# Where the rounding of three feed-forward weights stands in the steps of a gated cross-attention layer

## The chip, the cores and the metric

The kernel runs on one core of one Trainium2 chip. The metric is device time in microseconds (us) of one execution; less is better.

## The reference, cut to what matters

```python
# x, ctx: (16, 64, 256) f32; 8 heads of 8 channels, softmax over 256 positions
x = x + tanh(g_xattn) * xattn(layernorm(x), ctx, Wq, bq, Wk, bk, Wv, bv, Wo, bo)   # rope on q and k
def ffn(x, w_gating, w_linear):            # every operand is rounded to float8 e4m3 first
    gate = gelu(qdot(x, w_gating[0]))      # w_gating: (2, 256, 1024) f32
    return qdot(gate * qdot(x, w_gating[1]), w_linear)     # w_linear: (1024, 256) f32
x = x + tanh(g_ffn) * ffn(layernorm(x), w_gating, w_linear)
```

The rounding to e4m3 is what the change moves. For each weight w the kernel makes a power of two from its exponent (`w_pow`), adds it (`w_sum = w + w_pow`) and takes it away again (`w8 = w_sum - w_pow`, stored as bf16).

## The kernel before

The 16 batches are worked as 8 tiles (TILES) of two batches, 128 partitions (2 times 64 channels) by 256 positions. Each engine runs the same list of steps, k from -3 to 7, by `run_steps`; steps 1 to 4 are a loop in hardware, the others are written out. In step k

- `project` (k up to 4): TensorE projects tile k+3, ScalarE takes the result (`take_rope`), GpSimd turns it (`rotate_by_cos`, `rotate_by_sin`);
- `split` (-2 to 5): tile k+2 is cut into three bf16 parts, by ScalarE and GpSimd in turns (`take_part0`, the `left` of `split_parts`, `take_part1`, the end of `split_parts`). SyncE's queue stores the parts to DRAM (L362), waits until they are stored, and reads them back spread out as `q_exp` and `k_exp` (L384);
- `maxima` (-1 to 6): TensorE makes the scores of tile k+1 with the positions turned (L962), one unit u of 16 after the other into two banks (four banks for tile 0), and VectorE reduces each unit to its maxima (`max_cols`, L837);
- `exps` (0 to 7): TensorE makes the scores of tile k (L980), ScalarE their exponentials (L641), TensorE weighs the values (`pv_ps`, L994);
- `finish` (1 to 7): tile k-1 gets divided (VectorE `divide`, at u = 2 to 5, with L770 the product), projected out, added to x (`residual`, GpSimd L496), normed again (VectorE and the twelve small products of `second_newton` on GpSimd, then `second_apply`, VectorE L808), and rounded (`round_second`, GpSimd L502 and L504).

Every engine works its own list strictly in order, and waits at semaphores. After step 7 comes the feed-forward stage. It needs the first two weights at its start and the third some time later.

The weights in these lists: GpSimd issues the loads of weights 0, 1, 2 (L430, 1 MB each) in steps -3, -2, -1. VectorE makes `w_pow` of weights 0 and 1 (L823 and L826, 2048 columns each) at the end of step -2, of weight 2 in step 7 after the first unit. GpSimd adds (L438) and rounds (L443) in halves of 1024 columns: weight 0 in step -1; weight 1 is added in step 5 (one half between `split_parts` and `residual`, one behind `second_newton`) and rounded at the head of step 6; weight 2 in step 7.

Of the kernel before, what the change touches and what calls it, by code (L numbers as in the profile page):

```python
# [19 lines left out]
TILES = B // 2  # L20
# [47 lines left out]
def flamingo_layer(nc, x, ctx, g_xattn, g_ffn, w_heads, b_heads, wo_bv, w_gating, w_linear, cos_sin, ident, ones, out):  # L68
# [10 lines left out]
    with ExitStack() as stack:  # L79
# [176 lines left out]
        def wait(eng, s, count):  # L256

            if isinstance(count, int) and count <= 0:
                return
            eng.wait_ge(s, count)  # L260
# [18 lines left out]
        def is_step(k, *steps):  # L279
            return isinstance(k, int) and k in steps  # L280
# [134 lines left out]
        def _(pool):  # L415
# [7 lines left out]
            def load_weights(n):  # L423
                if n < 2:
                    src = w_gating[n].rearrange("(c p) f -> p c f", p=P)
                    stage = w_stage[n][:].rearrange("p (c f) -> p c f", c=KC)
                else:
                    src = w_linear.rearrange("(f p) t -> p f t", p=P)
                    stage = w_stage[n][:].rearrange("p (f t) -> p f t", t=T)
                pool.dma_start(stage, src).then_inc(wts_loaded[n], 16)  # L430

            def half_of(t, c):
                return t[:, c * HID:(c + 1) * HID]

            def add_weights(n, c):
                pool.wait_ge(wts_pow, 2 * n + 2)
                wait(pool, wts_ready, 2 * n)
                nc.gpsimd.tensor_tensor(half_of(w_sum, c), half_of(w_stage[n], c), half_of(w_pow[n], c),  # L438
                                        ALU.add).then_inc(wts_sum, 1)

            def round_weights(n, c):
                pool.wait_ge(wts_sum, 2 * n + c + 1)
                nc.gpsimd.tensor_tensor(half_of((w_gate8, w_up8, w_down8)[n], c), half_of(w_sum, c),  # L443
                                        half_of(w_pow[n], c), ALU.subtract).then_inc(wts_ready, 1)

            def split_parts(i):

                pool.wait_ge(qk_ready, i + 1)
                pool.wait_ge(part0_ready, i + 1)
                wait(pool, part2_ready, i)  # L450
                wait(pool, part1_ready, i)
                nc.gpsimd.tensor_tensor(left1[:], qk[:], parts[:, 0, :], ALU.subtract).then_inc(left_ready, 1)  # L452
                pool.wait_ge(left_ready, i + 1)
                pool.wait_ge(part1_ready, i + 1)
                nc.gpsimd.tensor_tensor(parts[:, 2, :], left1[:], parts[:, 1, :],  # L455
                                        ALU.subtract).then_inc(part2_ready, 1)
# [5 lines left out]
            def rotate_by_cos(i):  # L462
                pool.wait_ge(rope_done, 4 * i + 2)
                wait(pool, qk_ready, i)
                nc.gpsimd.tensor_tensor(of_both(by_cos[:]), of_both(rope_a[:]), table[0],  # L465
                                        ALU.mult).then_inc(cos_done, 1)
# [27 lines left out]
            def residual(i):  # L494
                pool.wait_ge(y_ready, i + 1)
                nc.gpsimd.tensor_tensor(x_sb[:, cols(i, T)], x_sb[:, cols(i, T)], attn_y[:],  # L496
                                        ALU.add).then_inc(x1_ready, 1)

            def round_second(i):
                pool.wait_ge(xn2_ready, 3 * i + 3)  # L500
                pool.wait_ge(xnb_ready, i + 1)
                nc.gpsimd.tensor_tensor(xn2_sum[:], xn2[:], xn2_pow[:], ALU.add).then_inc(xn2_summed, 1)  # L502
                pool.wait_ge(xn2_summed, i + 1)
                nc.gpsimd.tensor_tensor(xn_b[:, cols(i, T)], xn2_sum[:], xn2_pow[:],  # L504
                                        ALU.subtract).then_inc(xnb_ready, 1)
# [2 lines left out]
            pool.wait_ge(b_loaded, 16 * B_DMAS)  # L508

            def step(k, par, project, split, maxima, exps, finish):  # L510
                if is_step(k, TILES - 2):
                    round_weights(1, 0)
                    round_weights(1, 1)
                if is_step(k, TILES - 1):
                    add_weights(2, 0)
                    add_weights(2, 1)
                if split:
                    split_parts(k + 2)
                if is_step(k, -2):
                    load_weights(1)  # L520
                if is_step(k, TILES - 3):
                    add_weights(1, 0)
                if is_step(k, -1):
                    load_weights(2)
                    add_weights(0, 0)
                    add_weights(0, 1)
                if project:
                    rotate_by_cos(k + 3)
                if is_step(k, -1):
                    round_weights(0, 0)  # L530
                if finish:
                    residual(k - 1)
                    if not is_step(k, TILES - 1):
                        second_newton(k - 1)
                if project:
                    rotate_by_sin(k + 3)
                if is_step(k, -3):
                    load_weights(0)
                if is_step(k, -1):
                    round_weights(0, 1)  # L540
                if is_step(k, TILES - 3):
                    add_weights(1, 1)
                if is_step(k, TILES - 1):
                    round_weights(2, 0)
                if finish:
                    round_second(k - 1)
                if is_step(k, TILES - 1):
                    round_weights(2, 1)
            run_steps(pool, step)


# [147 lines left out]
        def _(dve):  # L699
# [120 lines left out]
            def weight_powers(n):  # L820
                power = w_pow[n][:]
                dve.wait_ge(wts_loaded[n], 16)
                nc.vector.tensor_scalar(power.bitcast(I32), w_stage[n][:].bitcast(I32), F32_EXPONENT, None,  # L823
                                        ALU.bitwise_and).then_inc(wts_pow, 1)
                dve.wait_ge(wts_pow, 2 * n + 1)
                nc.vector.tensor_scalar(power, power, E4M3_MAGIC, E4M3_MAGIC * E4M3_MIN_NORMAL, ALU.mult,  # L826
                                        ALU.max).then_inc(wts_pow, 1)

            def step(k, par, project, split, maxima, exps, finish):
                for u in range(UNITS):  # L830
                    if maxima:
                        i = k + 1
                        s, h = u // H, u % H
                        dve.wait_ge(max_done, UNITS * i + u + 1)
                        if h == 0:
                            wait(dve, maxpart_ready, 4 * (i - 1) + 2 * s + 2)
                        nc.vector.tensor_reduce(max_cols[:, s, 2 * h:2 * h + 2],  # L837
                                                maxima_ps(i, u)[:].rearrange("p (c t) -> p c t", c=KC),
                                                AX.X, ALU.max).then_inc(reduced, 1)
                    if u == 0 and exps:  # L840
                        max_low(k, 1)
                    if u == 0 and is_step(k, TILES - 1):
                        weight_powers(2)
                    if u in (2, 3, 4, 5) and finish:
                        divide(k - 1, 1 - par, u - 2)
                    if u == 8 and maxima:
                        max_high(k + 1, 0)
                    if u == 9 and maxima:
                        max_low(k + 1, 0)
                    if u == 9 and finish:  # L850
                        second_stats(k - 1)
                    if u == 10 and finish:
                        second_moments(k - 1)
                    if u == 10 and finish:
                        second_guess(k - 1)
                    if u == 12 and is_step(k, TILES - 1):
                        second_last_newton(k - 1, 0, NEWTON_STEPS)
                    if u == 14 and finish:
                        second_apply(k - 1)
                    if u == 15 and finish:  # L860
                        second_powers(k - 1, 0)
                    if u == 15 and maxima:
                        max_high(k + 1, 1)
                    if u == 15 and finish:
                        second_powers(k - 1, 1)
                if is_step(k, -2):
                    weight_powers(0)
                    weight_powers(1)
            run_steps(dve, step)

            for part in range(4):
# [299 lines left out]
```

## Time and profile before

| | |
|---|---|
| time, median of 3 runs | 232.15 us (231.18 to 232.75) |
| span of the profiled execution | 232.3 us |
| VectorE (DVE) busy | 200.5 us, 86% |
| TensorE (PE) busy | 164.7 us, 71% |
| GpSimd (POOL) busy | 137.6 us, 59% |
| ScalarE (ACT) busy | 126.2 us, 54% |
| chain that ended last, by engine | DVE 44%, PE 20%, issue 16%, POOL 7%, DMA 4%, ACT 3% |

The profile shows one execution. The first answer to read is the share of each engine, the second is the chain of waits: the work that ended last, followed back, which tells which engine's work set the time in each stretch. The timeline gives each instruction with its start, its duration and, in brackets, how long its engine stood idle before it and what it waited for. An instruction that is much longer than its equals was held up while it ran.

### The profile page before, as it was taken

Reading aid. Unit: us, or ns where it says so; the run is one execution under the profiler, and the core shown is the slowest. Engines: PE = TensorE matmul, PEld = TensorE weight load, DVE = VectorE, ACT = ScalarE, POOL = GpSimd, SP = SyncE. Lnnn points to the kernel's source line nnn. Section 1 sums busy time; section 2 is a strip of 40 time slices with the busy share of each in tenths; the row PEclk is TensorE's granted clock in tenths of the full one; section 3 lists DMA queues with packets and bytes.
Section 4 is the critical chain, followed back from the end, with each engine's and each line's share of the span. In section 5 each row is a group of like instructions: output and inputs, shape, how many; then the busy total and the mean of one; then the engine's idle time right before and its main releaser. Section 6 shows DMA issues by size and latency. Waiting matters only on the chain.

```text
span 232.3 us, 4457 instructions
## 1 busy us (share of the span) xinstructions
PE 164.7 (71%) x1316; PEld 93.0 (40%) x1316; DVE 200.5 (86%) x395; ACT 126.2 (54%) x260; POOL 137.6 (59%) x167
## 2 busy tenths in 40 slices
PE   0614043587999989979979978868885849696341
PEld 0413022255565545645546644434452414343130
DVE  3899999977679989979899899879995797999982
ACT  0423101026788778768769667536676838576002
POOL 8098378655434477476486487575369553775621
PEclk9999555567999999999999999979999997999755
DMA  4599697230534553442634535430000000000024
GB/s 122 141 219 336 213 181 255 57 71 26 147 63 94 165 105 80 132 104 79 152 70 120 110 69 156 77 69 4 3 4 3 0 0 3 0 0 0 0 57 124
DMA packets 33354, 20.94 MB, mean 90 GB/s; under 512 B 3701, under 2 KB 32373, under 8 KB 33333
## 3 DMA queue, kind: packets, MB, share of 16 engines
q1 hardware_dynamic: 31064, 16.90, 31.6%
q0 software_dynamic: 864, 3.28, 3.8%
q10 hardware_dynamic: 1408, 0.56, 0.9%
q8 instruction: 8, 0.13, 0.3%
q14 instruction: 10, 0.07, 0.1%
HBM read 13.13 MB, written 7.34 MB: 88 GB/s over the span
## 4 chain that ended last, share of the span: by engine, by line
DVE 44%; PE 20%; issue 16%; POOL 7%; DMA 4%; ACT 3%; SPq 2%; POOLq 1%; DVEq 0%; ACTq 0%
DVE max_cols L837 10%; PE max_ps L962 5%; PE pv_ps L994 5%; DVE act_pow L883 4%; PE exp_ps L980 3%; DVE w_pow L826 3%; DVE o_t L770 2%; DMA k_exp<-parts_dram 2%; DVE act_b L879 2%; DVE norm L298 2%; DVE w_pow L823 2%; DVE act_sum L891 2%; DVE xn L808 1%; ACT probs L641 1%; POOL norm L486 1%
## 5 line engine op out<-in xcount | busy, mean ns | idle before, releaser
L837 DVE TENSOR_REDUCE max_cols<-max_ps 128x2 f32<-128x512 f32 x120 | 78.9, 676 | 13.3 <-PE max_ps L962 12.7
L641 ACT ACTIVATE probs<-exp_ps 128x512 f32<-128x512 f32 x120 | 69.4, 597 | 36.9 <-PE exp_ps L980 35.7
L962 PE MATMUL max_ps<-k_exp,q_exp 128*128 128x256 bf16 x240 | 49.3, 291 | 26.1 <-DMA k_exp<-parts_dram 13.1
L980 PE MATMUL exp_ps<-q_exp,k_exp 128*128 128x256 bf16 x240 | 46.2, 277 | 0.4 <-DVE max_cols L837 0.4
L962 PEld LDWEIGHTS max_ps<-k_exp,q_exp 128*128 128x128 bf16 x240 | 17.3, 101 | 55.4 <-DVE max_cols L837 28.7
L994 PE MATMUL pv_ps<-probs,v_ext 128*32 128x256 f32 x512 | 35.1, 393 | 0.6 <-ACT probs L641 0.5
L980 PEld LDWEIGHTS exp_ps<-q_exp,k_exp 128*128 128x128 bf16 x240 | 23.4, 99 | 5.6 <-issue 1.7
L994 PEld LDWEIGHTS pv_ps<-probs,v_ext 128*32 128x32 f32 x512 | 13.5, 110 | 13.7 <-issue 4.7
L455 POOL TENSOR_TENSOR parts<-left,parts 128x512 bf16<-128x512 f32 x8 | 9.5, 1190 | 13.0 <-ACT parts L614 13.0
L438 POOL TENSOR_TENSOR w_sum<-w_stage,w_pow 128x1024 f32<-128x1024 f32 x6 | 16.0, 2686 | 1.1 <-DVE w_pow L826 1.1
L471 POOL TENSOR_TENSOR by_sin<-rope_b,rope_sb 128x512 f32<-128x512 f32 x8 | 10.1, 1267 | 10.7 <-ACT rope_b L594 10.7
L946 PE MATMUL misc_b<-xn_sb,w_proj 128*128 128x256 f32 (+1 forms) x16 | 7.0, 528 | 12.8 <-DVE xn_sb L720 12.8
L465 POOL TENSOR_TENSOR by_cos<-rope_a,rope_sb 128x512 f32<-128x512 f32 x8 | 10.2, 1271 | 7.2 <-ACT rope_a L594 7.1
L502 POOL TENSOR_TENSOR xn_sum<-xn,xn_pow 128x256 f32<-128x256 f32 x8 | 7.2, 900 | 11.5 <-DVE xn_pow L817 11.5
L594 ACT ACTIVATE rope_a<-misc_b,b_proj 128x256 f32<-128x256 f32 x16 | 6.7, 476 | 11.2 <-PE misc_b L942 11.2
L486 POOL TENSOR_TENSOR norm<-norm 128x1 f32<-128x1 f32 x18 | 3.5, 194 | 14.7 <-DVE norm L291 13.8
L452 POOL TENSOR_TENSOR left<-qk,parts 128x512 f32<-128x512 f32 x8 | 9.4, 1170 | 4.6 <-ACT parts L610 4.6
L883 DVE TENSOR_SCALAR act_pow<-act_b 128x1024 int16<-128x1024 int16 x8 | 11.0, 1376 | 0.2
L312 POOL TENSOR_TENSOR q_exp<-act_sum,act_pow 128x1024 bf16<-128x1024 bf16 x4 | 9.4, 2356 | 2.8 <-DVE act_sum L891 2.8
L477 POOL TENSOR_TENSOR qk<-by_cos,by_sin 128x512 f32<-128x512 f32 x8 | 10.1, 1265 | 1.2 <-POOL by_sin L471 0.5
L496 POOL TENSOR_TENSOR x_sb<-x_sb,attn_y 128x256 f32 (+1 forms) x8 | 5.9, 732 | 7.7 <-ACT attn_y L622 7.7
L312 POOL TENSOR_TENSOR k_exp<-act_sum,act_pow 128x1024 bf16<-128x1024 bf16 x3 | 7.6, 2519 | 4.6 <-DVE act_sum L891 4.6
(117 smaller groups left out, 339.6 us busy)
## 6 DMA issues: line engine op xcount, KB each, us to landing
parts_dram<-parts SPq DMA_DIRECT2D x16, 192.0 KB, 2.4
q_exp<-parts_dram SPq DMA_DIRECT2D x16, 192.0 KB
k_exp<-parts_dram SPq DMA_DIRECT2D x16, 192.0 KB
w_stage<-in_w_gating POOLq DMA_DIRECT2D x2, 1024.0 KB, 6.9
parts_dram<-parts SPq DMA_DIRECT2D x16, 128.0 KB, 2.0
ctx_v<-in_ctx SPq DMA_DIRECT2D x16, 64.0 KB, 2.2
parts_dram<-parts SPq DMA_DIRECT2D x16, 64.0 KB, 2.0
w_stage<-in_w_linear POOLq DMA_DIRECT2D x1, 1024.0 KB, 8.0
```

Of the source, the lines that this page charges most:

```text
L312: eng.tensor_tensor(act8[m // PAIRS][:, at:at + 2 * HALF], act_sum[:, m % 2], act_pow[:, m % 2], ALU.subtract).then_inc(ready, 1)
L438: nc.gpsimd.tensor_tensor(half_of(w_sum, c), half_of(w_stage[n], c), half_of(w_pow[n], c), ALU.add).then_inc(wts_sum, 1)
L455: nc.gpsimd.tensor_tensor(parts[:, 2, :], left1[:], parts[:, 1, :], ALU.subtract).then_inc(part2_ready, 1)
L465: nc.gpsimd.tensor_tensor(of_both(by_cos[:]), of_both(rope_a[:]), table[0], ALU.mult).then_inc(cos_done, 1)
L471: nc.gpsimd.tensor_tensor(of_both(by_sin[:]), of_both(rope_b[:]), table[1], ALU.mult).then_inc(sin_done, 1)
L477: nc.gpsimd.tensor_tensor(qk[:], by_cos[:], by_sin[:], ALU.add).then_inc(qk_ready, 1)
L641: nc.scalar.activation(probs[:, u % 8, :], scores_ps(k, u)[:], ACT.Exp, scale=SCORE_SCALE).then_inc(exp_done, 1)
L837: nc.vector.tensor_reduce(max_cols[:, s, 2 * h:2 * h + 2], maxima_ps(i, u)[:].rearrange("p (c t) -> p c t", c=KC), AX.X, ALU.max).then_inc ...
L883: nc.vector.tensor_scalar(power.bitcast(I16), product.bitcast(I16), BF16_EXPONENT, None, ALU.bitwise_and).then_inc(act_ready, 1)
L962: mm = nc.tensor.matmul(maxima_ps(i, u)[:, c * T:(c + 1) * T], q_exp[p][:, u * T + c * P:u * T + (c + 1) * P], k_exp[p][:, u * T:(u + 1) * ...
L980: mm = nc.tensor.matmul(scores_ps(i, u)[:, c * T:(c + 1) * T], k_exp[p][:, at + c * P:at + (c + 1) * P], q_exp[p][:, at:at + T], start=Tru ...
L994: mm = nc.tensor.matmul(pv_ps[p][32 * g:32 * g + 32, s * T:(s + 1) * T], v_ext[p][:, (c * 2 + s) * H + 2 * g + hl, :], probs[:, (4 * n + g ...
```

## The change

The three loads are issued together by GpSimd in step 0, after `rotate_by_sin(3)`. Weight n is made ready in step 5+n: VectorE makes `w_pow` of weight n after the first unit of the step; GpSimd adds both halves at the head of the step, ahead of `split_parts`, rounds the first half between `second_newton` and `round_second`, and the second half behind `round_second`. For weight 2 the order within step 7 is the old one.

```diff
             def step(k, par, project, split, maxima, exps, finish):
-                if is_step(k, TILES - 2):
-                    round_weights(1, 0)
-                    round_weights(1, 1)
-                if is_step(k, TILES - 1):
-                    add_weights(2, 0)
-                    add_weights(2, 1)
+                n = k - (TILES - 3) if is_step(k, *range(TILES - 3, TILES)) else None
+                if n is not None:
+                    add_weights(n, 0)
+                    add_weights(n, 1)
                 if split:
                     split_parts(k + 2)
-                if is_step(k, -2):
-                    load_weights(1)
-                if is_step(k, TILES - 3):
-                    add_weights(1, 0)
-                if is_step(k, -1):
-                    load_weights(2)
-                    add_weights(0, 0)
-                    add_weights(0, 1)
                 if project:
                     rotate_by_cos(k + 3)
-                if is_step(k, -1):
-                    round_weights(0, 0)
                 if finish:
                     residual(k - 1)
                     if not is_step(k, TILES - 1):
                         second_newton(k - 1)
                 if project:
                     rotate_by_sin(k + 3)
-                if is_step(k, -3):
-                    load_weights(0)
-                if is_step(k, -1):
-                    round_weights(0, 1)
-                if is_step(k, TILES - 3):
-                    add_weights(1, 1)
-                if is_step(k, TILES - 1):
-                    round_weights(2, 0)
+                if is_step(k, 0):
+                    for w in range(3):
+                        load_weights(w)
+                if n is not None:
+                    round_weights(n, 0)
                 if finish:
                     round_second(k - 1)
-                if is_step(k, TILES - 1):
-                    round_weights(2, 1)
+                if n is not None:
+                    round_weights(n, 1)
...
-                    if u == 0 and is_step(k, TILES - 1):
-                        weight_powers(2)
+                    if u == 0 and is_step(k, *range(TILES - 3, TILES)):
+                        weight_powers(k - (TILES - 3))
...
-                if is_step(k, -2):
-                    weight_powers(0)
-                    weight_powers(1)
             run_steps(dve, step)
```

## Rows read from the trace of the kernel before

**Rows 1.** Windows: busy us of each engine, granted TensorE clock, DMA share, GB/s

```profile
120.10:136.80 16.70, 15.39 (x154) 9.12 (x150) 15.64 (x35) 12.72 (x28) 10.54 (x20) 1.00 0.45 105
...
45.00:50.00 5.00, 4.73 (x19) 3.39 (x19) 3.40 (x7) 1.09 (x3) 0.84 (x1) 0.50 0.32 74
...
55.00:60.00 5.00, 5.00 (x37) 3.27 (x36) 2.55 (x5) 2.93 (x6) 1.40 (x2) 0.74 0.36 102
```

**Rows 2.** Chain that ended last, in order of time (start, us, what)

```profile
30.65 1.23 DVE w_pow L823
31.90 1.48 DVE w_pow L826
...
34.54 3.25 DVE w_pow L826
37.78 5.38 DVE max_cols L837 x9
...
96.69 4.20 DMA k_exp<-parts_dram
```

**Rows 3.** Timeline of PE: start, us, engine, line, operation, [idle before <-releaser]

```profile
31.78 1.01 PE L962 MATMUL max_ps<-k_exp,q_exp 128*128 128x256 bf16 x4 [11.49 <-DMA k_exp<-parts_dram]
...
151.77 0.39 PE L962 MATMUL max_ps<-k_exp,q_exp 128*128 128x256 bf16 x2 [1.06 <-DMA k_exp<-parts_dram]
```

**Rows 4.** Timeline of SyncE's queue around two waits for stored parts

```profile
20.51 0.70 SPq L380 DMA_DIRECT2D q_exp<-zero_rows  x1
26.75 0.34 SPq L384 DMA_DIRECT2D q_exp<-parts_dram  x1
...
78.03 0.67 SPq L380 DMA_DIRECT2D q_exp<-zero_rows  x1
79.59 0.33 SPq L384 DMA_DIRECT2D q_exp<-parts_dram  x1
```

**Rows 5.** Timeline of DVE, steps -1 and 0: the small operations on maxima

```profile
43.09 1.36 DVE L747 TENSOR_SCALAR max_parts<-max_cols 128x16 bf16<-128x16 f32 x1
...
44.97 0.16 DVE L753 SCALAR_TENSOR_TENSOR max_parts<-max_cols,max_parts 128x16 bf16<-128x16 f32 x1
...
52.41 1.79 DVE L753 SCALAR_TENSOR_TENSOR max_parts<-max_cols,max_parts 128x16 bf16<-128x16 f32 x1
```

**Rows 6.** DMA issues on the page: KB each, median us from issue to landing

```profile
w_stage<-in_w_gating POOLq DMA_DIRECT2D x2, 1024.0 KB, 6.9
```

**Rows 7.** Timeline of POOL: weight work, the split of tile 7, the residual in step 7

```profile
30.59 1.76 POOL L430 DMA_DIRECT2D w_stage<-in_w_linear  x1
...
42.08 2.34 POOL L443 TENSOR_TENSOR w_gate<-w_sum,w_pow 128x1024 bf16<-128x1024 f32 x1
...
138.51 1.16 POOL L452 TENSOR_TENSOR left<-qk,parts 128x512 f32<-128x512 f32 x1
...
174.39 4.83 POOL L438 TENSOR_TENSOR w_sum<-w_stage,w_pow 128x1024 f32<-128x1024 f32 x2
179.24 0.73 POOL L496 TENSOR_TENSOR x_sb<-x_sb,attn_y 128x256 f32<-128x256 f32 x1
```

**Rows 8.** Timeline of DVE in steps 5, 6 and 7

```profile
140.81 0.40 DVE L770 TENSOR_TENSOR o_t<-o_t,inv_sum 128x256 f32<-128x256 f32 x1
...
150.30 2.41 DVE L808 TENSOR_SCALAR xn<-x_sb,moments,norm 128x256 f32<-128x256 f32 x1
...
156.82 0.69 DVE L837 TENSOR_REDUCE max_cols<-max_ps 128x2 f32<-128x512 f32 x1 [1.56 <-PE max_ps L962]
...
169.41 0.41 DVE L808 TENSOR_SCALAR xn<-x_sb,moments,norm 128x256 f32<-128x256 f32 x1
...
170.95 1.22 DVE L823 TENSOR_SCALAR w_pow<-w_stage 128x2048 int32<-128x2048 int32 x1
172.20 1.63 DVE L826 TENSOR_SCALAR w_pow<-w_pow 128x2048 f32<-128x2048 f32 x1
...
174.88 2.14 DVE L770 TENSOR_TENSOR o_t<-o_t,inv_sum 128x256 f32<-128x256 f32 x1
...
185.31 0.72 DVE L762 STREAM_TRANSPOSE o_t<-pv_ps 128x512 f32<-128x512 f32 x1 [0.80 <-PE pv_ps L994]
```

## The prediction

> **What bounds the kernel now.** I read the shares on the page first, then the windows, then the chain in order of time, and then the timelines of VectorE, GpSimd and SyncE's queue side by side wherever weight work stands. In a steady step VectorE is busy 15.64 of 16.70 us and TensorE 15.39 [rows 1]: VectorE has about 1 us to spare, so what is put on it in such a step is paid nearly in full, and work on another engine is paid where VectorE waits for it. At the start the chain is VectorE alone: the last thing ahead of the first reduce of maxima (37.78) is `w_pow` of weights 0 and 1, begun at 30.65 [rows 2]. TensorE had its first maxima ready soon after 31.78 [rows 3] and then stood behind VectorE. TensorE runs at half of its full clock there (0.50, that is 1.2 GHz, at 45 to 50; 0.74 on average at 55 to 60, all of it busy) [rows 1]. So the change takes work out of a stretch that VectorE sets, and puts it into steps 5 and 6, which VectorE sets too. The sign is decided by what the work costs at either place.
>
> **The start: removed.** Two `w_pow` go from step -2: VectorE is free at 30.65 and not at 37.78, 7.1 us [rows 2]. Is there work for it then? TensorE's first maxima waited for `k_exp` until 31.78 [rows 3]. That read was issued behind a wait for stored parts, which lasted from 21.2 (20.51 + 0.70) to 26.75, 5.5 us; the same wait later on, with no weight in flight, lasts 0.9 us (78.7 to 79.59) [rows 4]. The loads that flew then are gone from there, so I expect the read 4.6 us sooner, and TensorE with maxima in its banks at about 28, ahead of VectorE. I take the whole 7.1. If the read came no sooner, the reduces would start one unit after 31.78, at about 32.4, and 5.4 would be left. GpSimd's adds and rounds of weight 0 go from step -1. VectorE's small operations on the maxima are 0.16 us when nothing hinders them, and 1.36 and 1.79 beside these halves (the one at 43.09 runs until the half of 42.08 + 2.34 ends) [rows 5, 7]: 1.36 + 1.79 - 2 x 0.16 = 2.8 us more. Sum of the start: -9.9. The clock could add to it: without these stalls TensorE has fewer pauses, and the 0.74 over 5 us [rows 1] may become 1.00, up to 1.3 us, and about as much again in step -1. I take none of it and keep -12.4 as the far bound; the near one is -5.4.
>
> **Step 0 and 1: added.** Three issues stand on GpSimd behind `rotate_by_sin(3)`, up to 1.76 us each [rows 7], ahead of `split_parts(3)`, for which ScalarE waits between exponentials, and behind it SyncE's stores of tile 3. Then 3 MB are in flight at the turn of steps 0 and 1. One load of 1 MB needs 6.9 us to land [rows 6], so three need some 10 to 15. In this time fall the read-back of tile 2's second half, tile 3's stores and its read-back (4.20 us undisturbed [rows 2]), on which the next step's first maxima hang. In the start such a flight made the wait for stores 4.6 us longer (5.5 against 0.9) [rows 4]. Nothing of it if the transfers have room, 4.6 if they haven't; as each has 1 to 3 us before VectorE would miss it, I take +2.
>
> **Step 5: added.** (a) `w_pow` of weight 0 after the first unit: at the same place in step 7 the pair took 1.22 + 1.63 = 2.85 [rows 8]. TensorE can only fill two banks meanwhile, so VectorE's list is late by all of it. (b) GpSimd's adds now stand ahead of `split_parts(7)` and wait for `w_pow`. On the clock of the kernel before, `w_pow` ends at 137.6 + 2.8 = 140.4, two adds of 4.83 together [rows 7] end at 145.2, and `left` of tile 7 starts there instead of at 138.51 [rows 7], 6.7 later. Queued behind it: ScalarE's `take_part1(7)` and through it the exponentials from the sixth on, the end of the split, SyncE's stores and read-back of tile 7, and `residual(4)`. (c) L770 in `divide` falls beside the second add: 2.14 as in step 7 instead of 0.40 [rows 8], +1.7. By then VectorE is 4.6 late itself, which hides most of (b). The parts are some 6 us late, TensorE already waited 1.06 us for this very read-back [rows 3], but VectorE did not yet want the unit. I take +0.7 for (b). L808 at the end of the step waits for a half in both versions (2.41 [rows 8]). Sum +5.2; bounds 2.8 (only `w_pow`) and 8 (the whole 6.7 and some of the clock).
>
> **Step 6: added.** `w_pow` of weight 1 now meets GpSimd at the half `round_weights(0, 1)` left over from step 5. In the start the second instruction of the pair took 3.25 beside such a half and 1.48 alone [rows 2], so the pair costs 1.2 + 3.25 = 4.5. L770 meets an add: +1.3, somewhat less than in step 5. L808 now meets `round_weights(1, 0)`, which starts the moment `second_newton` ends: 0.41 becomes 2.41 [rows 8], +2.0. VectorE waited 1.56 us for TensorE at the second unit [rows 8], which `w_pow` covers. 4.5 + 1.3 + 2.0 - 1.6 = +6.2; bounds 2.85 - 1.6 = 1.3, and 7.8 (nothing covered). The old rounds at the head of step 6 cost the path nothing that I count.
>
> The page "SBUF — State Buffer" of the Trainium skill (section "Who interferes with whom") says that VectorE and GpSimd share a pair of ports which whoever starts first holds for the whole instruction, and that a reduce never takes part. The trace agrees with it in L826, 3.25 us against 1.48 [rows 2]. By this rule every `tensor_scalar` and every product of two SBUF operands that meets a half waits for its end, which gives the 12.4 us of the late steps below; if the two shared without blocking, 4.8 would be left, as in the first rival.
>
> **Step 7: moved.** `w_pow` of weight 2 stays. `round_weights(1, 1)` is new ahead of the two adds: 2.34 us [rows 7], so `residual(6)` moves from 179.24 to 181.6 [rows 7], and VectorE's norm of tile 6 with it, until it meets the `divide` of tile 7 at 185.31, ahead of which 0.80 was idle [rows 8]. That leaves 1.5; as L770 may then miss the last half, I take +1 (0 to 2.4).
>
> **Sum.** -9.9 + 2 + 5.2 + 6.2 + 1 = +4.5 on the profiled 232.3, so 236.8; the median of the runs is 0.15 below that span, hence 236.7.
>
> **Rivals.** First, faster: the halves on GpSimd don't hold VectorE up in steps 5 and 6. Then the late price is 2.85 + 0.7 in step 5 and 2.85 - 1.6 in step 6, 4.8 in all, and -9.9 + 2 + 4.8 = -3.1: 229.2. It decides as soon as the late price is below 7.9. For it speaks that L770 and L808 have undisturbed instances (0.40, 0.41); against it the 2.14, 2.41 and 3.25 [rows 2, 8], each beside a half. Second, about the same: the start gives its far bound, since TensorE gets to full clock and step 0 with VectorE idle 2.4 of 5 us at 55 to 60 [rows 1] shortens too. -12.4 + 2 + 12.4 = +2: 234.1; with a somewhat smaller late price it is 232. Third, the loads starve SyncE's transfers: +4.6 for +2, and the start gives but 5.4 + 2.8, since something else held the first read: 236.7 + 2.6 + 1.7 = 241. For it speaks the 5.5 us wait [rows 4]; against it, that step 1 has more room than the start. Fourth, the change does not do what it says, and the first reduces start no earlier: excluded but for the bound above, as VectorE has nothing else ahead of them.
>
> **Chances.** The forecast (234.6 to 239.5 as its own range) 0.48; third rival 0.12; second 0.20; first 0.20. Faster or slower by over 1%, about what a measurement of this kernel can tell from no change, begins at 229.8 and 234.5. Slower 0.60, the same 0.20, faster 0.20. The range 229.5 to 242.5 leaves out half of the first rival and a little above the third.
>
> **What would show it.** In the profile of the changed kernel: the first `max_cols` at 30 to 31 (if at 32 or later, the read-back was not sooner); the maxima of the second tile about 10 us earlier than before; no small operation over 1 us in steps -1 and 0; the wait for tile 3's stores longer than 0.9 us, and TensorE idle for `k_exp` at the head of step 2. In step 5 `w_pow` at 2.8 us and L770 near 2; ScalarE idle for `left` of tile 7; a step of 22 us against 17. In step 6 L826 near 3.3 and L808 near 2.4, a step of 23 us. From the last `max_cols` to the end the same within 1.5 us. Wrong would make it: L770, L808 and L826 undisturbed in steps 5 and 6, or a start that gives more than 12.

## The result, and the profile after

The changed kernel takes 239.32 us in the median (238.96 to 240.42, 4 runs) against 232.45 for the kernel before (231.18 to 233.95, 4 runs): a ratio of 1.0291, 95% interval 1.0235 to 1.0347. It is slower, by more than the 236.7 that was forecast. The spans of the two profiled executions are 238.6 and 232.3 us; a span is about 1.8 us less than the time taken of the same execution (240.42 for the 238.6), so spans are compared with spans and times with times. A few executions of a kernel are slower as a whole, and the ratios leave them out.

The page of the changed kernel: its shares, TensorE's clock in 40 slices, and the chain by engine.

```profile
PE 168.6 (71%) x1313; PEld 93.4 (39%) x1316; DVE 201.4 (84%) x395; ACT 125.9 (53%) x260; POOL 138.4 (58%) x167
...
PEclk9999555999976999999999979997999788979655
...
DVE 36%; PE 20%; issue 19%; POOL 13%; DMA 5%; ACT 4%; POOLq 1%; DVEq 0%; SPq 0%; ACTq 0%
```

The shares have hardly moved (VectorE 201.4 us, it was 200.5), as the same work is done elsewhere; they can't tell where 6.3 us went. What tells it is the start of each step, read off VectorE's timeline as the start of the first `max_cols` of the step (for step 7, which has none, the start of its first small operation on the maxima):

| VectorE begins | before | after | after minus before |
|---|---|---|---|
| step -1 | 37.7 | 31.5 | -6.2 |
| step 0 | 51.8 | 43.3 | -8.5 |
| step 1 | 70.0 | 59.5 | -10.5 |
| step 2 | 86.5 | 82.05 | -4.4 |
| step 5 | 136.8 | 132.4 | -4.4 |
| step 6 | 153.75 | 154.7 | +1.0 |
| step 7 | 170.9 | 176.0 | +5.1 |
| third product of the feed-forward stage | 198.2 | 204.5 | +6.2 |
| end of the span | 232.3 | 238.6 | +6.3 |

So 10.5 us are won up to step 1, 6.1 are lost in step 1, 5.4 in step 5, 4.1 in step 6 and 1.2 behind it. Lines are numbered anew in the changed kernel: L822 is the old L837, L705 the old L720, L732 and L738 the old L747 and L753, L755 the old L770, L793 the old L808, L808 and L811 the old L823 and L826, L944 and L962 the old L962 and L980, L861 the old L879.

**The start.** First SyncE's queue, then TensorE's first maxima, VectorE's timeline and GpSimd's.

```profile
20.11 0.70 SPq L380 DMA_DIRECT2D q_exp<-zero_rows  x1
22.05 0.34 SPq L384 DMA_DIRECT2D q_exp<-parts_dram  x1
```

```profile
26.95 1.01 PE L944 MATMUL max_ps<-k_exp,q_exp 128*128 128x256 bf16 x4 [5.86 <-DMA k_exp<-parts_dram]
```

```profile
25.39 3.70 DVE L705 TENSOR_SCALAR xn_sb<-x_sb,moments,norm 128x256 f32<-128x256 f32 x6
...
31.50 1.28 DVE L822 TENSOR_REDUCE max_cols<-max_ps 128x2 f32<-128x512 f32 x2
...
36.88 0.17 DVE L732 TENSOR_SCALAR max_parts<-max_cols 128x16 bf16<-128x16 f32 x1
...
43.88 0.64 DVE L738 SCALAR_TENSOR_TENSOR max_parts<-max_cols,max_parts 128x16 bf16<-128x16 f32 x1
```

```profile
25.52 1.29 POOL L452 TENSOR_TENSOR left<-qk,parts 128x512 f32<-128x512 f32 x1 [0.78 <-ACT parts L595]
27.61 1.34 POOL L455 TENSOR_TENSOR parts<-left,parts 128x512 bf16<-128x512 f32 x1 [0.79 <-ACT parts L599]
```

The wait for the stored parts of tile 0 is 1.2 us (20.81 to 22.05) where it was 5.5 [rows 4]; TensorE has maxima at 26.95 instead of 31.78 [rows 3], and VectorE reduces them from 31.50. I had expected 30.65. GpSimd's split of tile 1 (L452, L455) now falls beside the six operations of L705, which take 3.70 us (2.03 before, when the split began at 27.55, behind them); 0.9 of the 1.7 come back, since the cast of `ident_b` behind them, which met the end of the split before (1.15), takes 0.21. The small operations, 1.36 and 1.79 before [rows 5], are at 0.17 and 0.64.

**Step 1.** The windows of steps 0 and 1, and of steps 5 and 6 (columns as in rows 1):

```profile
43.28:59.47 16.19, 15.19 (x148) 9.65 (x152) 12.60 (x22) 13.29 (x32) 7.29 (x7) 1.00 0.34 85
59.47:82.05 22.58, 17.31 (x152) 9.64 (x146) 15.44 (x35) 13.09 (x29) 11.63 (x22) 0.85 0.73 221
132.38:154.73 22.35, 15.16 (x134) 7.81 (x126) 20.25 (x37) 10.96 (x23) 14.75 (x20) 0.92 0.36 83
154.73:175.97 21.24, 14.79 (x136) 7.65 (x134) 20.25 (x37) 9.36 (x18) 15.88 (x19) 0.92 0.05 6
```

Step 1 lasts 22.58 us, with VectorE busy 15.44 of it: it stands 7 us. The chain in order of time shows for what, then TensorE's timeline and SyncE's queue:

```profile
61.61 8.79 DMA q_exp<-max_rows
70.52 0.60 PE exp_ps L962 x2
```

```profile
70.52 0.60 PE L962 MATMUL exp_ps<-q_exp,k_exp 128*128 128x256 bf16 x2 [4.33 <-DMA q_exp<-max_rows]
```

```profile
58.90 0.47 SPq L384 DMA_DIRECT2D k_exp<-parts_dram  x1
61.61 0.64 SPq L350 DMA_DIRECT2D q_exp<-max_rows  x1
...
68.61 0.93 SPq L380 DMA_DIRECT2D q_exp<-zero_rows  x1
75.14 0.33 SPq L384 DMA_DIRECT2D q_exp<-parts_dram  x1
```

It is the smallest transfer of all, the 8 KB with which the maxima of the second half are laid beside q (L350). TensorE may not begin the scores of that half before it has landed, 8.79 us after its issue, while 3 MB of weights are in flight. TensorE stands 4.33 us, and what comes after runs slower. The windows around it: at 72 to 74 the clock is at 0.50 (1.2 GHz), behind the stretch in which TensorE did nothing. The 16 products that weigh the values take 1.94 us there (71.90) and 1.07 before the stall (63.23).

```profile
64.00:66.00 2.00, 2.00 (x22) 1.01 (x14) 2.00 (x4) 2.00 (x6) 2.00 (x2) 1.00 1.01 401
...
68.00:70.00 2.00, 0.00 (x0) 0.00 (x0) 0.00 (x0) 0.00 (x0) 0.00 (x0) 0.63 1.05 345
...
72.00:74.00 2.00, 2.00 (x18) 0.67 (x19) 0.69 (x3) 0.60 (x1) 0.00 (x0) 0.50 0.76 227
```

The wait that I had expected to be the dear one, for the stores of tile 3 (69.54 to 75.14, 5.6 us), is there too, but it lies within the first one's shadow: neither TensorE nor VectorE waits for the read-back of tile 3 in step 1 or at the head of step 2.

**Steps 5 to 7.** VectorE, then GpSimd:

```profile
134.44 1.63 DVE L811 TENSOR_SCALAR w_pow<-w_pow 128x2048 f32<-128x2048 f32 x1
...
139.19 1.89 DVE L755 TENSOR_TENSOR o_t<-o_t,inv_sum 128x256 f32<-128x256 f32 x1
...
144.63 0.69 DVE L822 TENSOR_REDUCE max_cols<-max_ps 128x2 f32<-128x512 f32 x1 [1.16 <-PE max_ps L944]
...
156.83 1.63 DVE L811 TENSOR_SCALAR w_pow<-w_pow 128x2048 f32<-128x2048 f32 x1
...
172.52 2.41 DVE L793 TENSOR_SCALAR xn<-x_sb,moments,norm 128x256 f32<-128x256 f32 x1
...
187.37 0.43 DVE L770 BATCH_NORM_STATS2 stats<-x_sb 128x6 f32<-128x256 f32 x1 [4.49 <-POOL x_sb L496]
...
194.43 2.08 DVE L861 TENSOR_TENSOR act_b<-ctx_sb 128x1024 bf16<-128x1024 bf16 x1
```

```profile
140.76 1.34 POOL L452 TENSOR_TENSOR left<-qk,parts 128x512 f32<-128x512 f32 x1
...
157.35 3.32 POOL L443 TENSOR_TENSOR w_gate<-w_sum,w_pow 128x1024 bf16<-128x1024 f32 x1
```

`w_pow` costs VectorE 2.8 us in either step; the product L755 takes 1.89 where it took 0.40 [rows 8]; `left` of tile 7 starts 8.4 us into step 5, and VectorE waits 1.16 us for the unit behind it. In step 6 L811 is 1.63 and not 3.25: VectorE got through first, and it was GpSimd's half that lasted 3.32. L755 takes 1.85 there, 0.91 before, and L793 takes 2.41 instead of 0.41 [rows 8]. In step 7 VectorE waits 4.49 us for the residual (2.25 before), and the first product of the feed-forward stage meets the last half, 2.08 us.

### The profile page after: what moved, and what is told of

It reads as the page before. It is cut to its first block, busy times and chain, and to the rows that moved or that the text cites. A ratio compares the mean times of both kernels' runs of the same rounds, so it can differ in the third digit from the quotient of the medians.

```text
span 238.6 us, 4454 instructions
## 1 busy us (share of the span) xinstructions
PE 168.6 (71%) x1313; PEld 93.4 (39%) x1316; DVE 201.4 (84%) x395; ACT 125.9 (53%) x260; POOL 138.4 (58%) x167
## 4 chain that ended last, share of the span: by engine, by line
DVE 36%; PE 20%; issue 19%; POOL 13%; DMA 5%; ACT 4%; POOLq 1%; DVEq 0%; SPq 0%; ACTq 0%
DVE max_cols L822 9%; PE max_ps L944 6%; PE pv_ps L976 4%; DVE act_pow L865 4%; PE exp_ps L962 4%; DMA q_exp<-max_rows 4%; DVE xn L793 2%; DVE xn_sb L705 2%; POOL w_sum L438 2%; DVE norm L298 2%; DVE act_b L861 1%; DMA x_sb<-in_x 1%; DVE norm L306 1%; ACT probs L626 1%; POOL norm L486 1%
## 5 line engine op out<-in xcount | busy, mean ns | idle before, releaser
L822 DVE TENSOR_REDUCE max_cols<-max_ps 128x2 f32<-128x512 f32 x120 | 79.1, 677 | 18.0 <-PE max_ps L944 17.6
L944 PE MATMUL max_ps<-k_exp,q_exp 128*128 128x256 bf16 x240 | 49.7, 293 | 24.0 <-DVE max_cols L822 17.4
L962 PE MATMUL exp_ps<-q_exp,k_exp 128*128 128x256 bf16 x240 | 47.5, 284 | 5.7 <-DMA q_exp<-max_rows 4.3
L944 PEld LDWEIGHTS max_ps<-k_exp,q_exp 128*128 128x128 bf16 x240 | 17.5, 101 | 53.1 <-DVE max_cols L822 32.6
L976 PE MATMUL pv_ps<-probs,v_ext 128*32 128x256 f32 x512 | 37.0, 410 | 0.1
L962 PEld LDWEIGHTS exp_ps<-q_exp,k_exp 128*128 128x128 bf16 x240 | 23.7, 101 | 12.1 <-issue 5.9
L976 PEld LDWEIGHTS pv_ps<-probs,v_ext 128*32 128x32 f32 x512 | 14.0, 114 | 14.4 <-issue 5.3
L928 PE MATMUL misc_b<-xn_sb,w_proj 128*128 128x256 f32 (+1 forms) x16 | 6.5, 496 | 13.8 <-DVE xn_sb L705 13.8
L438 POOL TENSOR_TENSOR w_sum<-w_stage,w_pow 128x1024 f32<-128x1024 f32 x6 | 14.2, 2382 | 1.4 <-DVE w_pow L811 1.2
L455 POOL TENSOR_TENSOR parts<-left,parts 128x512 bf16<-128x512 f32 x8 | 9.4, 1181 | 9.4 <-ACT parts L599 9.4
L452 POOL TENSOR_TENSOR left<-qk,parts 128x512 f32<-128x512 f32 x8 | 9.6, 1198 | 2.9 <-ACT parts L595 2.9
L793 DVE TENSOR_SCALAR xn<-x_sb,moments,norm 128x256 f32 (+1 forms) x8 | 10.6, 1324 | 0.0
## 6 DMA issues: line engine op xcount, KB each, us to landing
w_stage<-in_w_linear POOLq DMA_DIRECT2D x1, 1024.0 KB, 12.4
```

What stands on the lines that cost most here:

```text
L793: nc.vector.tensor_scalar(xn2[:], x_sb[:, cols(i, T)], moments2[:, 0:1], norm2[2][:], ALU.subtract, ALU.mult).then_inc(xn2_ready, 1)
L822: nc.vector.tensor_reduce(max_cols[:, s, 2 * h:2 * h + 2], maxima_ps(i, u)[:].rearrange("p (c t) -> p c t", c=KC), AX.X, ALU.max).then_inc ...
L944: mm = nc.tensor.matmul(maxima_ps(i, u)[:, c * T:(c + 1) * T], q_exp[p][:, u * T + c * P:u * T + (c + 1) * P], k_exp[p][:, u * T:(u + 1) * ...
L962: mm = nc.tensor.matmul(scores_ps(i, u)[:, c * T:(c + 1) * T], k_exp[p][:, at + c * P:at + (c + 1) * P], q_exp[p][:, at:at + T], start=Tru ...
L976: mm = nc.tensor.matmul(pv_ps[p][32 * g:32 * g + 32, s * T:(s + 1) * T], v_ext[p][:, (c * 2 + s) * H + 2 * g + hl, :], probs[:, (4 * n + g ...
```

## The experiments

All ratios below are against the kernel before, run on the same chip; the intervals are half to one per cent wide to each side, so the steps' lengths in the profiles carry the finer comparisons.

**1. Loads back in the start.** In the changed kernel, the `for w in range(3)` of step 0 goes and

```diff
+                if is_step(k, -2):
+                    load_weights(1)
+                if is_step(k, -1):
+                    load_weights(2)
...
+                if is_step(k, -3):
+                    load_weights(0)
```

> The changed kernel, with only the three loads put back to steps -3, -2 and -1. Theory: in the changed kernel the 3 MB in flight hold up SyncE's 8 KB transfer of the maxima (8.79 us from issue to release in step 1), TensorE stands 4.3 us and then runs at 1.2 GHz for a while; from the start of step 1 to the start of step 2 this costs about 6 us. Loads in the start cost little, as VectorE is not free before 31.5 us and the first read-back then lands at about 31.8. So about 239.3 - 6 + 0.5 = 234. Rival: step 1 is longer because the earlier start makes GpSimd's and ScalarE's shares of it meet otherwise, the loads being innocent: 238 to 239.

Measured: 235.83 us, 1.0152 (1.0045 to 1.0259), span 234.1. Step 1 is 16.64 us long instead of 22.58:

```profile
60.94:77.58 16.64, 15.53 (x151) 9.07 (x147) 15.42 (x35) 13.15 (x29) 9.13 (x19) 1.00 0.50 119
```

The loads in the start cost 0.8 us at step -1 and 1.5 at step 1 (60.9 against 59.5). So the loads in step 0 cost 5.9 us in step 1, and having them out of the start is worth 1.5: the theory, with a start somewhat dearer than the 0.5 expected. The wait for the stored parts of tile 0 is back at 5.6 us (20.77 to 26.41), so it is the loads that had made it long.

**2. The same loads from ScalarE's queue.** `load_weights` is issued by ScalarE behind its last exponential of step 0, not by GpSimd.

> The changed kernel, with the three loads issued by ScalarE's queue after its last exponential of step 0 instead of by GpSimd. Theory (bytes in flight): the transfer of the maxima is held up as before, time within 1.5 us of 239.3, and some 1 to 2 us may come on top for the issues on ScalarE. Rival (the 2.5 us of issuing on GpSimd ahead of the split of tile 3, or the descriptors made by GpSimd): 236 or less.

Measured: 240.75 us, 1.0343 (1.0252 to 1.0435), span 238.9; step 1 is 23.9 us long (58.3 to 82.2). Who issues does not matter, the bytes in flight do. But the victim changes, which I had not expected: TensorE now waits for a read-back, and not for the transfer of the maxima. From the waits of TensorE at 54 to 84:

```profile
PE max_ps L953 <- DMA k_exp<-parts_dram: 5.6, 2, 5.3
```

**3. One load late.** Weights 0 and 1 are loaded in steps -3 and -2, only weight 2 in step 0.

> The changed kernel with weights 0 and 1 loaded in steps -3 and -2 and only weight 2, 1 MB, loaded in step 0. Theory (SyncE's 8 KB transfer of the maxima waits about as long as the weight bytes in flight need, some 2.5 us for each MB at the 345 to 400 GB/s seen, and step 1 has a slack of about 4 us for it): step 1 at 17 us or less against 22.6, time as with all loads early, 235 to 236. Rival (any weight load in flight there holds the transfer until it has landed, 7 us, and TensorE stands): 238 or more.

Measured: 236.03 us, 1.0232 (1.0127 to 1.0338), span 232.6 (the profile is of the fastest execution, 234.41). The window of step 1:

```profile
59.58:76.16 16.58, 15.12 (x150) 8.99 (x146) 15.52 (x35) 12.49 (x28) 9.99 (x20) 1.00 0.73 181
```

One MB in flight costs the step nothing, three cost 6 us. That fits a step which hides a flight up to its own slack and pays beyond it; where between one and three MB the cost begins was not tried. The page "DMA: Bandwidth & Descriptors" of the Trainium skill (section "Queues, rings and completion order") says that each DMA engine takes turns between the queues that have work, a packet at a time. The trace of the changed kernel agrees in that SyncE's transfer was slowed and not shut out: the 8 KB landed at 70.40, the last weight about 73.5 (issued at 61.08, 12.4 us to land). The turns themselves no run here shows.

**4. Nothing late.** The powers, adds and rounds of weights 0 and 1 are left out; their rounded weights are zeros, so the output is not the layer's.

```diff
-                if n is not None:
+                if n == 2:
                     add_weights(n, 0)
                     add_weights(n, 1)
...
-                    if u == 0 and is_step(k, *range(TILES - 3, TILES)):
-                        weight_powers(k - (TILES - 3))
+                    if u == 0 and is_step(k, TILES - 1):
+                        weight_powers(2)
```

> The changed kernel without any weight work in steps 5 and 6: the powers, adds and rounds of weights 0 and 1 are left out (their rounded weights are zeros written in the prologue), only weight 2 is made in step 7; the loads stay. Theory (the late work costs 5.4 us in step 5, 4.1 in step 6, 1.2 in step 7, and the start keeps its gain): 239.3 - 10.7 = 228.6, perhaps 1 less. Rival (part of the longer steps 5 and 6 comes from the loads' delay or from elsewhere): above 231.

**5. Powers only.** As 4, with VectorE's powers of both weights back in steps 5 and 6, and still none of their adds and rounds.

> As e4_no_late, but VectorE makes the powers of weights 0 and 1 in steps 5 and 6, with no adds or rounds of these weights on GpSimd. Theory: the powers cost 2.85 us each on VectorE, less the 1.6 us that VectorE idles at the head of step 6: 4 to 5.7 over e4_no_late, so about 233.5; the other 5 to 6 us of the changed kernel come from VectorE's operations that wait for GpSimd's halves and from the order on GpSimd. Rival (the powers alone are the late price): 238 to 239.

Measured: 225.74 us, 0.9678 (0.9588 to 0.9768), span 224.3, without the late work, and 233.17 us, 0.9986 (0.9939 to 1.0033), span 231.4, with the powers alone. The windows of steps 5 and 6, first without anything, then with the powers:

```profile
131.85:147.24 15.39, 12.92 (x130) 7.08 (x123) 14.09 (x36) 9.98 (x20) 7.26 (x18) 1.00 0.44 102
147.24:162.80 15.56, 13.57 (x139) 7.62 (x138) 14.52 (x34) 10.04 (x21) 4.24 (x15) 1.00 0.14 28
```

```profile
132.15:150.74 18.59, 14.65 (x134) 7.96 (x126) 16.88 (x37) 10.39 (x22) 8.60 (x17) 0.91 0.34 84
150.74:170.12 19.38, 14.94 (x136) 7.80 (x134) 17.01 (x37) 9.73 (x21) 5.44 (x15) 0.91 0.11 23
```

| step | nothing | powers | powers and halves (changed kernel) | kernel before |
|---|---|---|---|---|
| 5 | 15.4 | 18.6 | 22.35 | 16.95 |
| 6 | 15.6 | 19.4 | 21.2 | 17.1 |

Two `w_pow` of 2.8 us cost 7.0 us together, a little more than themselves (TensorE's clock falls to 0.91 on average); GpSimd's halves and their order cost another 3.8 and 1.9. The late price of the changed kernel is 12.6 us over empty steps, 9.5 over the kernel before, which had the adds and the rounding of weight 1 there already. That difference is also why run 4 came out 2.9 us under the 228.6 expected: I had taken off only what the change added.

**6. The order in step 5.** In the changed kernel, `split_parts` goes ahead of the two adds.

> The changed kernel with one order changed: GpSimd splits tile 7 ahead of the two adds in step 5, as it did before. Theory (step 5 is 22.35 us because of VectorE's powers, 2.85, the product L755 beside an add, 1.5, and 1.2 in which TensorE waits for the exponential behind the late split): 0.5 to 1.5 us less than the changed kernel, since the adds then stand ahead of the residual and may make that late instead. Rival (the late split and the late read-back of tile 7 carry most of step 5's 5.4 us): 3 us less or more.

Measured: 238.78 us, 1.0321 (1.0213 to 1.0430), span 238.1. VectorE in step 5:

```profile
139.08 0.40 DVE L755 TENSOR_TENSOR o_t<-o_t,inv_sum 128x256 f32<-128x256 f32 x1
...
141.39 1.29 DVE L822 TENSOR_REDUCE max_cols<-max_ps 128x2 f32<-128x512 f32 x2 [0.69 <-PE max_ps L944]
142.96 0.69 DVE L822 TENSOR_REDUCE max_cols<-max_ps 128x2 f32<-128x512 f32 x1 [0.27 <-PE max_ps L944]
143.56 1.79 DVE L732 TENSOR_SCALAR max_parts<-max_cols 128x16 bf16<-128x16 f32 x1
```

The product is undisturbed, but the adds now meet the operation of 16 columns, 1.79 us. Step 5 is 22.15 us long, as it was (22.35). The order moves the collision and does not take it away: the product gains 1.5 us and the wait of 1.16 us is gone, but the small operation loses 1.3 (0.48 to 1.79), and two shorter waits (0.69 and 0.27) come in. The rival, 3 us or more for the late split, falls. This fits the page "SBUF — State Buffer" of the Trainium skill (section "Who interferes with whom"), by which the order of issue and not the shape of an operation decides who is blocked: 16 columns pay 1.79 us here, as 256 paid 1.89 in the changed kernel.

**7. Weight work into the gaps of the start.** Starting from the kernel before. VectorE's part:

```diff
+                    if u in (4, 6) and is_step(k, -1):
+                        weight_powers(0, (u // 2 - 2,))
+                    if u in (5, 11) and is_step(k, 0):
+                        weight_powers(1, (u // 6,))
...
-                if is_step(k, -2):
-                    weight_powers(0)
-                    weight_powers(1)
```

GpSimd adds weight 0 between `rotate_by_cos(2)` and `rotate_by_sin(2)` in step -1, and rounds it at the same place in step 0.

> From the kernel before, loads in their old places: the powers of weight 0 go into step -1 on VectorE (after the fifth and the seventh unit), those of weight 1 into step 0 (after the sixth and the twelfth unit); GpSimd adds weight 0 in step -1 and rounds it in step 0, each between the two rotations, where it waited 5 to 6 us for ScalarE. Steps 5 to 7 as in the kernel before. Theory (the powers cost their whole time only where VectorE alone sets the pace; in steps -1 and 0 VectorE waits for TensorE 1.6 and 3.5 us): the start keeps 6 to 9 us of its gain and nothing is paid later, 3 to 7 us faster than before. Rival (moved weight work costs its full time wherever it goes before step 5, and the adds hold up VectorE's small operations there as they did): within 1.5 us of the kernel before.

Measured: 231.74 us, 1.0022 (0.9968 to 1.0075), span 231.4: the time that the rival gave. VectorE, then TensorE:

```profile
32.55 1.29 DVE L839 TENSOR_REDUCE max_cols<-max_ps 128x2 f32<-128x512 f32 x2 [2.74 <-PE max_ps L965]
...
40.38 1.34 DVE L747 TENSOR_SCALAR max_parts<-max_cols 128x16 bf16<-128x16 f32 x1
...
42.23 1.78 DVE L753 SCALAR_TENSOR_TENSOR max_parts<-max_cols,max_parts 128x16 bf16<-128x16 f32 x1
```

```profile
44.16 0.26 PE L1007 MATMUL misc_b<-ident_b,max_parts 128*32 128x128 bf16 x1 [5.58 <-DVE max_parts L753]
```

The start gains 5.2 us and step -1 gives 2.9 of it back (17.0 us long against 14.1): two powers, and the adds beside both small operations, behind which TensorE stands 5.58 us. Step 1 still begins 2.7 us sooner (67.3 against 70.0). In this profile 1.5 of them go in step 6, where nothing was changed: the product meets a rounding of weight 1. The kernel before, then this one:

```profile
159.44 0.91 DVE L770 TENSOR_TENSOR o_t<-o_t,inv_sum 128x256 f32<-128x256 f32 x1
```

```profile
155.39 2.42 DVE L770 TENSOR_TENSOR o_t<-o_t,inv_sum 128x256 f32<-128x256 f32 x1
```

So the rival's mechanism is only part of the loss. The profiled execution (233.18) was one of the slower of ten (231.12 to 233.24); whether all of them have this collision is not known. The trace shows the repair too: VectorE idles 2.74 us ahead of its first reduce, as long as one `w_pow` lasts.

**8. One weight in that gap, and roundings only behind the small operations.** From the kernel before: `weight_powers(0)` stays at the end of step -2, the powers of weight 1 move; GpSimd rounds a half of weight 0 in step -1 and the other in step 0, each behind the first half's small operations. VectorE, then GpSimd:

```diff
+                    if u in (3, 6) and is_step(k, 0):
+                        weight_powers(1, (u // 3 - 1,))
...
                 if is_step(k, -1):
+                    pool.wait_ge(maxpart_ready, 2)
                     round_weights(0, 0)
+                if is_step(k, 0):
+                    pool.wait_ge(maxpart_ready, 6)
+                    round_weights(0, 1)
```

> From the kernel before: the powers of weight 0 stay at the end of step -2, where VectorE would idle 2.7 us for the first read-back anyway (seen in e8_in_gaps); only those of weight 1 move, into step 0 after the fourth and the seventh unit. GpSimd adds weight 0 at the head of step -1 as before, but rounds its halves one in step -1 and one in step 0, each only after VectorE's small operations on the first half's maxima are done. Theory (the operations of 16 columns lose 1.2 to 1.8 us each beside a half, and a `w_pow` is free where VectorE would idle): first reduce at 33.5 instead of 37.7, no small operation over 1.3 us in step -1, step 1 starting 5 to 6 us sooner than before, 227 to 229. Rival (what e8_in_gaps lost, it lost by the powers in steps -1 and 0 alone and TensorE's half clock, which stays): 230 to 232.

**9. The same, with one add moved.** `add_weights(1, 1)` of step 5 goes from behind `second_newton` to behind `round_second`.

> As e9_one_in_gap, with the second add of weight 1 in step 5 moved from the place behind `second_newton` to behind `round_second`, so that VectorE's L808 does not meet it (2.41 us before, 0.41 undisturbed). Theory: L808 near 0.4 and step 5 by 0.5 to 1.5 us shorter. Rival (TensorE waits for the read-back of tile 7 at that place anyway, 1.06 us): no difference.

Measured: 228.87 us, 0.9907 (0.9865 to 0.9949), span 225.7 (run 8), and 225.20 us, 0.9779 (0.9722 to 0.9836), span 222.3 (run 9). So run 8 is 0.9% and run 9 2.2% faster than the kernel before, where the changed kernel was 2.9% slower. Run 8, VectorE:

```profile
33.15 1.27 DVE L841 TENSOR_REDUCE max_cols<-max_ps 128x2 f32<-128x512 f32 x2
...
38.52 0.68 DVE L749 TENSOR_SCALAR max_parts<-max_cols 128x16 bf16<-128x16 f32 x1
...
39.72 0.16 DVE L755 SCALAR_TENSOR_TENSOR max_parts<-max_cols,max_parts 128x16 bf16<-128x16 f32 x1
```

The first reduce is only 0.6 us later than in run 7 (32.55), with two `w_pow` instructions ahead of it, the small operations of step -1 are short, and step 1 begins at 63.3, 6.6 us sooner than before: the theory. L810 (the old L808) at the end of step 5, first without and then with the moved add:

```profile
143.65 2.41 DVE L810 TENSOR_SCALAR xn<-x_sb,moments,norm 128x256 f32<-128x256 f32 x1
```

```profile
142.00 0.41 DVE L810 TENSOR_SCALAR xn<-x_sb,moments,norm 128x256 f32<-128x256 f32 x1
```

Step 5 is 16.9 us long without and 15.2 with the moved add, 1.7 less (0.5 to 1.5 was expected), and step 6 0.3 less; the rival falls. That is 2.0 of the 3.4 us between the spans. Another 1.6 arise before step 5 (step 5 begins at 130.2 and at 128.5), where the two kernels are the same, and 0.3 are lost again behind step 6. The two profiles differ there in TensorE's clock in the window from 35 to 40, which the move of an add 90 us later can't explain:

```profile
35.00:40.00 5.00, 2.85 (x14) 1.59 (x13) 5.00 (x11) 0.84 (x2) 4.22 (x4) 0.77 0.77 261
```

```profile
35.00:40.00 5.00, 2.19 (x15) 0.76 (x13) 5.00 (x10) 0.82 (x3) 4.21 (x4) 1.00 0.67 231
```

Why the clock was up in one of them was not tried, so of the 3.7 us between the two times only the 2.0 are shown to be the add's.

## Why the prediction was right, and where its terms were off

The sign, the mechanism in kind and the size of the whole were right: 236.7 forecast, 239.3 measured, inside 229.5 to 242.5. That the number came within 2.6 us was partly luck: the loads were 4.1 too small and step 6 was 2.1 too large.

| term | forecast | measured (profiles) |
|---|---|---|
| start, to the beginning of step 1 | -9.9 | -10.5 |
| loads in steps 0 and 1 | +2 | +6.1 |
| step 5 | +5.2 | +5.4 |
| step 6 | +6.2 | +4.1 |
| step 7 and behind | +1 | +1.2 |
| sum | +4.5 | +6.3 |

- **Start.** The read-back came 4.7 us sooner (22.05 against 26.75), as forecast from the two waits for stores. The first reduce gained 6.2 and not 7.1, since L705 got slower beside GpSimd. The two small operations gave back 2.3 of the 2.8 counted and a third one 0.6 (0.78 at 51.11 before, 0.18 now); steps -1 and 0 together gave 1.4 more, with the clock at 1.00 in step 0 (0.91 before), which the forecast had named and taken none of. One small operation of step 0 still takes 1.22 (58.34), as it did before (68.84): it meets the end of the rope work, not a weight, so "no small operation over 1 us" did not hold.
- **Loads.** This is the step that failed, in size and in place. I listed the read-back of tile 2, the stores of tile 3 and their read-back as what the flight could hold up, and said that "each has 1 to 3 us before VectorE would miss it". I left out the transfer of the maxima, which TensorE awaits in every half step. I bounded the cost at 4.6 from a wait beside one or two MB, and took 2; three MB cost 6.1. That is above the bound: on top of the 4.33 us that TensorE stands, it works from 70.52 to about 75.3 at 0.50, which by my estimate costs another 2.4, less what slack the step has. Run 1 shows the cost of the flight (5.9), run 2 that the issuer is not the cause, run 3 that one MB costs nothing here. The third rival had this mechanism, with the wrong victim, and was given 0.12; its other half, a weak start, did not come.
- **Step 5.** `w_pow` 2.8 as said, the product 1.5 for 1.7, the unit behind the late split 1.2 for 0.7. Run 6 shows that an early split would not have helped: step 5 is 22.15 us long with it, as other delays come in.
- **Step 6.** Mis-sized: I took L826 (now L811) for 3.25 behind a half; it was 1.63. `round_second` still stood ahead of the half on GpSimd, and VectorE's second instruction got in between. 1.6 of the 2.1 too much is this, and 0.4 is the product, which lost 0.9 (0.91 to 1.85) for the 1.3 counted. L793 cost the 2.0 that was forecast.
- **The first rival** (the halves don't hold VectorE up) is refuted by run 5, powers alone 233.2 where the changed kernel takes 239.3, and by L755 and L793 at 1.9 and 2.4 us beside halves. Where it was decided: a late price below 7.9; it was 9.5 for steps 5 and 6.

## What to carry to other kernels

The same two instructions cost their full time in a step that their engine sets (7.0 us for twice 2.8), and 0.6 us where that engine would have waited 2.74 anyway: look for the idle time first, and move only as much as fits into it. When bulk loads are moved into a running pipeline, list every transfer of that stretch, the smallest above all, and ask who waits for each: 8 KB behind 3 MB cost 6 us, 8 KB behind 1 MB nothing. And look what VectorE has next where a long operation on GpSimd starts: one add, moved from ahead of a short operation of VectorE to behind it, gave 1.7 us in its step.

## What the runs showed that I had not expected

An 8 KB transfer took 8.79 us from issue to release while 3 MB were in flight and 345 to 401 GB/s were moved; after TensorE had stood 4.33 us its clock was at 0.50. An operation on 16 columns per partition took 1.79 us beside a half of 1024 columns, 0.17 without. Which of two colliding instructions pays depends on their order: in the kernel before, L826 took 3.25 us beside a half [rows 2]; in step 6 of the changed kernel it took 1.63, and the half 3.32 instead of 2.34.
